# One-hot masks made per feature pair, and PSUM banks shared out anew, in a DLRM tower on one core

## The edit

A part of the lookup work is now one chunk of a pair of features, and no longer two chunks of one feature. Its mask is made by one VectorE operation of 512 columns (before: two of 256); the eleventh feature has no partner and keeps two operations of 256. `onehot` goes through the chunks of both features in turn, each feature in a bank of its own, so that lookups hold four banks; groups and dots have one bank each (two each before), and in the last block they take two of the lookup banks in addition. Ids are loaded in a ring of two pairs (three features before), and the gather indices in four pieces through a ring of two. ScalarE makes the masks of parts 15, 23, 31, 35, 39 and 43 of the first block, and the order of table splits, evictions and groups in that block follows the pairs.

```diff
--- before
+++ after
...
-ACT_FEATURES = [3, 5, 7, 8, 9, 10]
-ACT_PART = PARTS - 1
+ACT_PARTS = [15, 23, 31, 35, 39, 43]
...
-IDB_RING = 3
+IDX_TILES, IDX_RING, IDX_AT = NT // 4, 2, (3, 5)
+IDB_RING = 2
...
-FIRST_GROUPS_AT = {3: 0, 5: 1, 7: 2, 8: 3}
+FIRST_GROUPS_AT = {1: 0, 2: 1, 3: 2, 4: 3}
+FIRST_LO_AT = {8 * (f // 2) + (1, 4)[f % 2]: f for f in range(NO - 1)}
+FIRST_LO_AT[CHUNKS * (PAIRS - 1) - 1] = NO - 1
...
-        tile_ps = pb("tile_ps", [P, 2, 512])
-        onehot_ps = pb("onehot_ps", [P, 2, 512])
-        dots_ps = pb("dots_ps", [P, 2, 512])
+        tile_ps = pb("tile_ps", [P, 1, 512])
+        onehot_ps = pb("onehot_ps", [P, 4, 512])
+        dots_ps = pb("dots_ps", [P, 1, 512])
         mlp_ps = pb("mlp_ps", [P, 2, 512])
...
-        last_quarters = [ps[:, i, 0:BLK] for ps in (tile_ps, onehot_ps) for i in range(2)]
+        def group_bank(n):
+            return onehot_ps[:, 0, :] if n >= LAST_GROUP and n % 2 == 1 else tile_ps[:, 0, :]
+        def unit_bank(n):
+            return onehot_ps[:, 1, :] if n >= UNITS * LAST and n % 2 == 1 else dots_ps[:, 0, :]
+        last_quarters = [tile_ps[:, 0, 0:BLK]] + [onehot_ps[:, i, 0:BLK] for i in (0, 2, 3)]
...
         def _(sp):
-            def load_idb(b, f):
-                n = lookup(b - 1, f)
+            def load_idb(b, v):
+                n = pair(b - 1, v)
                 if n >= IDB_RING:
-                    sp.wait_ge(mask_ready, dve_masks(FIRST_PARTS + PARTS * (n - IDB_RING + 1)))
-                sp.dma_start(idb[:, n % IDB_RING, :],
-                             ids_onehot[f:f + 1, b * BLK:(b + 1) * BLK].broadcast_to([P, BLK])
-                             ).then_inc(idb_in[n % IDB_RING], 16)
+                    last = n - IDB_RING + 1
+                    sp.wait_ge(mask_ready, dve_masks(FIRST_PARTS * (last // PAIRS + 1) + CHUNKS * (last % PAIRS)))
+                for f in range(2 * v, min(2 * v + 2, NO)):
+                    sp.dma_start(idb[:, n % IDB_RING, f % 2 * BLK:(f % 2 + 1) * BLK],
+                                 ids_onehot[f:f + 1, b * BLK:(b + 1) * BLK].broadcast_to([P, BLK])
+                                 ).then_inc(idb_in[n % IDB_RING], 16)
...
-            def act_mask(f):
-                n = PARTS * f + ACT_PART
-                slot = masks_at[mask_slot(n)][0:VP]
+            def act_mask(k):
+                v, i = part_pair(k)
+                slot = masks_at[mask_slot(k)][0:VP]
                 act.wait_ge(cmp_ready, 1)
-                act.wait_ge(first_idb_ready, f // 2 + 1)
-                if mask_before(n) > 0:
-                    act.wait_ge(mask_used, mask_before(n))
-                for c in range(PART):
-                    at = ACT_PART * PART + c
-                    far = nc.scalar.activation(slot[:, c, :], first_idb[f][0:VP, :], ACT.Abs,
-                                               bias=cmp[0:VP, at:at + 1], scale=-1.0)
+                act.wait_ge(first_idb_ready, v + 1)
+                if mask_before(k) > 0:
+                    act.wait_ge(mask_used, mask_before(k))
+                if 2 * v + 1 < NO:
+                    far = nc.scalar.activation(slot.rearrange("p c b -> p (c b)"), first_idb[v][0:VP, :], ACT.Abs,
+                                               bias=cmp[0:VP, i:i + 1], scale=-1.0)
+                else:
+                    for f, at, c in part_pieces(k):
+                        far = nc.scalar.activation(slot[:, c, :], first_idb[v][0:VP, 0:BLK], ACT.Abs,
+                                                   bias=cmp[0:VP, at:at + 1], scale=-1.0)
                 far.then_inc(act_distance, 1)
-                act.wait_ge(act_distance, act_masks(f))
+                act.wait_ge(act_distance, act_masks(k))
                 nc.scalar.activation(slot, slot.bitcast(f32), ACT.Relu, bias=1.0, scale=-1.0
...
                 nc.scalar.copy(samples[b % 2][:, :, NG + a:NG + z],
-                               onehot_ps[:, pair(b, v) % 2, 0:(z - a) * BLK].rearrange(
-                                   "p (k b) -> p b k", k=z - a)
+                               onehot_ps[:, pair(b, v) % 2 * 2:pair(b, v) % 2 * 2 + z - a, 0:BLK].rearrange(
+                                   "p k b -> p b k")
                                ).then_inc(onehot_ps_empty, 1)
...
                 nc.scalar.copy(samples[b % 2][:, q * P:(q + 1) * P, at:at + GROUP],
-                               tile_ps[:, n % 2, :].rearrange("p (k b) -> p b k", k=GROUP)
+                               group_bank(n).rearrange("p (k b) -> p b k", k=GROUP)
                                ).then_inc(tile_ps_empty, 1)
...
                 nc.scalar.copy(dst[:, :, at:at + UNIT_Q],
-                               dots_ps[:, u % 2, 0:UNIT_Q * FEATURES].rearrange("p (c j) -> p j c", c=UNIT_Q)
+                               unit_bank(UNITS * b + u)[:, 0:UNIT_Q * FEATURES].rearrange("p (c j) -> p j c", c=UNIT_Q)
                                ).then_inc(dots_ps_empty, 1)
...
                     empty_ids(f + 2)
-                if f in ACT_FEATURES:
-                    act_mask(f)
-                if f > 0 and f % 2 == 0:
-                    empty_onehot(0, f // 2 - 1)
-                if f - 1 in FIRST_GROUPS_AT:
-                    empty_group(0, FIRST_GROUPS_AT[f - 1])
+                if f % 2 == 0 and f >= 4:
+                    empty_onehot(0, f // 2 - 2)
+                    if f // 2 - 2 in FIRST_GROUPS_AT:
+                        empty_group(0, FIRST_GROUPS_AT[f // 2 - 2])
+                if f % 2 == 1 and f >= 5:
+                    act_mask(ACT_PARTS[f // 2 - 2])
+            for k in ACT_PARTS[3:5]:
+                act_mask(k)
+            empty_onehot(0, PAIRS - 2)
+            empty_group(0, FIRST_GROUPS_AT[PAIRS - 2])
+            act_mask(ACT_PARTS[5])
             empty_onehot(0, PAIRS - 1)
...
         def _(dve):
-            def masks(b, f, h):
-                k = lookup(b - 1, f)
-                if h == 0 and b == 0:
-                    dve.wait_ge(first_idb_ready, f // 2 + 1)
-                if h == 0 and b > 0:
-                    dve.wait_ge(idb_in[k % IDB_RING], 16 * (k // IDB_RING + 1))
-                ids = first_idb[f] if b == 0 else idb[:, k % IDB_RING, :]
-                n = PARTS * lookup(b, f) + h
+            def masks(b, k):
+                v, i = part_pair(k)
+                if i == 0 and b == 0:
+                    dve.wait_ge(first_idb_ready, v + 1)
+                if i == 0 and b > 0:
+                    dve.wait_ge(idb_in[v % IDB_RING], idb_landed(b, v))
+                ids = first_idb[v] if b == 0 else idb[:, v % IDB_RING, :]
+                n = FIRST_PARTS * b + k
                 if mask_before(n) > 0:
                     dve.wait_ge(mask_used, mask_before(n))
-                for c in range(PART):
-                    at = h * PART + c
-                    made = nc.vector.tensor_scalar(masks_at[mask_slot(n)][0:VP, c, :], ids[0:VP, :],
-                                                   cmp[0:VP, at:at + 1], None, ALU.is_equal)
+                slot = masks_at[mask_slot(n)][0:VP]
+                if 2 * v + 1 < NO:
+                    made = nc.vector.tensor_scalar(slot.rearrange("p c b -> p (c b)"), ids[0:VP, :],
+                                                   cmp[0:VP, i:i + 1], None, ALU.is_equal)
+                else:
+                    for f, at, c in part_pieces(k):
+                        made = nc.vector.tensor_scalar(slot[:, c, :], ids[0:VP, 0:BLK],
+                                                       cmp[0:VP, at:at + 1], None, ALU.is_equal)
                 made.then_inc(mask_ready, 1)
...
-            for f in range(NO):
-                for h in range(PARTS):
-                    if not by_act(0, f, h):
-                        masks(0, f, h)
-                    if f > 0 and h == PARTS // 2 - 1:
-                        split_lo(f - 1)
-            split_lo(NO - 1)
+            for k in range(FIRST_PARTS):
+                if not by_act(0, k):
+                    masks(0, k)
+                if k in FIRST_LO_AT:
+                    split_lo(FIRST_LO_AT[k])
...
         def _(pe):
-            def onehot(b, f, h):
-                n = pair(b, f // 2)
-                if f % 2 == 0 and h == 0 and n >= 2:
+            def onehot(b, k):
+                v, i = part_pair(k)
+                n = pair(b, v)
+                if i == 0 and n >= 2:
                     pe.wait_ge(onehot_ps_empty, n - 1)
-                if b == 0 and h == 0:
-                    pe.wait_ge(lo_ready, f + 1)
-                out = onehot_ps[:, n % 2, f % 2 * BLK:(f % 2 + 1) * BLK]
-                k = PARTS * lookup(b, f) + h
-                if by_act(b, f, h):
-                    pe.wait_ge(act_mask_ready, act_masks(f))
+                m = FIRST_PARTS * b + k
+                if by_act(b, k):
+                    pe.wait_ge(act_mask_ready, act_masks(k))
                 else:
-                    pe.wait_ge(mask_ready, dve_masks(k + 1))
-                for c in range(PART):
```

(120 more changed lines are left out.)

1 line of the change is left out of this document (added).

## What the kernel has to compute

```python
e = jnp.stack([tbl_0[ids[:, 0]], tbl_1[ids[:, 1]], ..., tbl_26[ids[:, 26]]], axis=1)   # 2048 x 27 x 128
dot = jnp.einsum('bnd,bmd->bnm', e, e)                 # 27 x 27 dot products per sample
z = dot.reshape(2048, 27 * 27)[:, idx]                 # the 351 pairs i < j
h = jnp.concatenate([z, dense_ctx], axis=1)            # 367 columns
h = jnp.maximum(h @ W_top1 + b_top1, 0.0)              # 512
h = jnp.maximum(h @ W_top2 + b_top2, 0.0)              # 256
y = h @ W_top3                                         # 2048 x 1
```

## Baseline

| | before |
|---|---|
| median of 3 runs | 364.83 us (364.73 to 365.16) |
| profiled execution, own time | 365.72 us |
| its span in the profile | 363.9 us |
| TensorE matmul busy | 333.6 us (92%) |
| TensorE weight load busy | 311.5 us (86%) |
| VectorE busy | 257.9 us (71%) |
| ScalarE busy | 143.8 us (40%) |
| GpSimd busy | 251.8 us (69%) |
| mean granted TensorE clock | 0.991 of full |

### Profiler output for the unedited kernel

The page is one execution under the profiler, slowest core; times in us unless marked ns, Lnnn a source line. Parts: engine busy times, 40 slices in busy tenths (PEclk is TensorE's granted clock), DMA queues, the critical chain, the costliest instruction groups (busy, mean ns, idle before and its releaser), DMA issues.

```text
span 363.9 us, 14567 instructions
## 1 busy us (share of the span) xinstructions
PE 333.6 (92%) x6379; PEld 311.5 (86%) x6379; DVE 257.9 (71%) x789; ACT 143.8 (40%) x260; POOL 251.8 (69%) x270
## 2 busy tenths in 40 slices
PE   2877899879999999999999999999999999987866
PEld 2766789778999989999999999999999999976865
DVE  6999759687876779676876778767966677722122
ACT  5567824523333434333333343342333332344212
POOL 5777777777777777777777777777777777771210
PEclk9999999989999999999999999999999999999989
DMA  7995284337535563437444654346533754343510
GB/s 202 259 252 140 58 216 105 90 83 173 141 82 104 128 159 103 87 98 165 135 84 100 148 156 98 87 113 149 130 86 92 166 139 94 73 109 92 94 31 0
DMA packets 52595, 43.86 MB, mean 121 GB/s; under 512 B 33272, under 2 KB 46634, under 8 KB 52533
## 3 DMA queue, kind: packets, MB, share of 16 engines
q1 hardware_dynamic: 40191, 23.54, 27.8%
q0 software_dynamic: 8448, 17.05, 20.0%
q10 hardware_dynamic: 3894, 2.34, 2.2%
HBM read 36.93 MB, written 5.98 MB: 118 GB/s over the span
## 4 chain that ended last, share of the span: by engine, by line
PE 80%; DVE 10%; DMA 3%; issue 3%; ACT 2%; SPq 1%; POOL 0%; DVEq 0%
PE onehot_ps L757 24%; PE onehot_ps L758 20%; PE dots_ps L784 13%; PE tile_ps L768 7%; PE mlp_ps L790 4%; PE mlp_ps L791 4%; PE mlp_ps L792 4%; DVE mask L627 4%; DVE tab_lo L633 3%; DMA zT<-dots_dram 2%; DVE h_hi L627 1%; DVE h_lo L627 1%; PE mlp_ps L839 1%; DMA dots_dram<-dots 1%; ACT emb L465 1%
## 5 line engine op out<-in xcount | busy, mean ns | idle before, releaser
L423 POOL DMA_INDIRECT rows<-tbl,idx x256 | 246.9, 965 | 80.3 <-issue 75.6
L627 DVE TENSOR_SCALAR mask<-idb,cmp 125x256 fp32r<-125x256 int32 x616 | 191.3, 382 | 36.8 <-PE onehot_ps L758 33.9
L757 PE MATMUL onehot_ps<-mask,tab_hi 125*128 125x256 f32 x666 | 172.6, 297 | 10.4 <-DVE tab_lo L633 6.4
L758 PE MATMUL onehot_ps<-mask,tab_lo 125*128 125x256 f32 x666 | 165.4, 286 | 0.0
L757 PEld LDWEIGHTS onehot_ps<-mask,tab_hi 125*128 125x128 f32 x666 | 128.8, 193 | 15.0 <-DVE tab_lo L633 7.6
L758 PEld LDWEIGHTS onehot_ps<-mask,tab_lo 125*128 125x128 f32 x666 | 129.2, 194 | 0.0
L474 ACT COPY emb<-tile_ps 128x512 f32<-128x512 f32 x64 | 43.0, 673 | 51.0 <-PE tile_ps L768 45.3
L784 PEld LDWEIGHTS dots_ps<-emb 128*27 128x27 f32 x4096 | 45.0, 104 | 18.3 <-issue 15.7
L465 ACT COPY emb<-onehot_ps 128x512 f32<-128x512 f32 (+1 forms) x48 | 38.1, 794 | 54.9 <-PE onehot_ps L758 54.8
L784 PE MATMUL dots_ps<-emb 128*27 128x27 f32 x4096 | 54.3, 192 | 5.3 <-issue 3.5
L768 PE MATMUL tile_ps<-ident,rows 128*128 128x128 f32 x256 | 38.8, 273 | 0.0
(11 more groups left out here) (82 smaller groups left out, 244.6 us busy)
## 6 DMA issues: line engine op xcount, KB each, us to landing
idb<-ids_onehot SPq DMA_DIRECT2D x77, 128.0 KB
dots_dram<-dots SPq DMA_DIRECT2D x28, 182.2 KB
emb<-tbl SPq DMA_DIRECT2D x11, 448.0 KB
rows<-tbl,idx POOLq DMA_INDIRECT x256
zT<-dots_dram ACTq DMA_DIRECT2D x12, 117.0 KB
zT<-dots_dram ACTq DMA_DIRECT2D x6, 104.0 KB
emb<-tbl SPq DMA_DIRECT2D x11, 52.0 KB
dots_dram<-dots SPq DMA_DIRECT2D x6, 91.1 KB
```

The costliest lines, as they stand in the source:

```text
L423: nc.gpsimd.indirect_dma_start(rows[:, n % RING, i, :], None, tables[feature][:, :], bass.IndirectOffsetOnAxis(idx[:, at:at + 1], 0)).then ...
L627: made = nc.vector.tensor_scalar(masks_at[mask_slot(n)][0:VP, c, :], ids[0:VP, :], cmp[0:VP, at:at + 1], None, ALU.is_equal)
L757: nc.tensor.matmul(out, tab_hi[0:VP, f, at, :], ones, start=(at == 0), stop=False)
L758: done = nc.tensor.matmul(out, tab_lo[0:VP, f, at, :], ones, start=False, stop=(at == CHUNKS - 1))
```

## Timing with the edit

The edit cost 6.2% of the run time.

| | before | after |
|---|---|---|
| median | 365.0 us (4 runs, 364.73 to 366.24) | 387.31 us (4 runs, 386.32 to 388.33) |
| ratio | | 1.062, 95% interval 1.057 to 1.067 |
| span of the profiled execution | 363.9 us | 384.4 us |
| VectorE busy | 257.9 us | 204.5 us |
| GpSimd busy | 251.8 us | 275.4 us |

What follows compares the result with a forecast made beforehand. TensorE was taken to set the time from about 50 us to the last block, leaving only the first stage to change: -0.7 - 1.0 + 1.2 + 0.2 = about -0.3 us, so 364.5 us, range 362.9 to 366.3.

Steps and rivals of the forecast that it cites:

- Step 1: From about 50 us to the last block: TensorE sets the time, busy 44.90 of 45 us and 49.91 of 50.
- Step 2: After 50 us: cheaper masks gain nothing, as lookups, transposes and dots stay; 565 ns for 512 columns against 584 for two of 256.
- Step 3: First stage, VectorE's chain until the first dots at 44.86 us: -0.7 - 1.0 + 1.2 + 0.2 = about -0.3 us.
- counter-case: Block 0: ScalarE falls behind, low splits gate whole pairs, first dots 1.5 us later, 366.3 us; slower by over 0.2%: 0.28.
- Step 4: Groups and dots: one bank each should be free, as a unit's lookups lie between two uses.

## Afterwards

### Why the prediction was wrong

It gave 364.5 us with a range of 362.9 to 366.3; the kernel took 387.31.

**The main cause.** The 512-column mask operation lengthens GpSimd's gather instructions, and GpSimd had no time to spare. Put alone into the kernel before (with one operation writing both masks of a part, so that the second chunk's own mask is left out), it took 384.95 us (1.056 times) and raised the gathers from 965 to 1045 ns; taken alone out of the changed kernel, it brought 387.31 down to 373.07 us and the gathers from 1057 to 960 ns. The form matters, and not the length alone: with a sum written out beside the mask, the same 512 columns took 742 ns instead of 481, the gathers went back to 970 ns, and the kernel took 377.41 us.

Two other readings of the trace are not the main cause. TensorE's mean granted clock was lower in the changed kernel (0.969 against 0.991 before), but with the width alone it was 0.987, and that kernel was still 5.6% slower. The transfers behind the gathers took longer as well: from the end of a gather instruction to the end of its last packet it is about 7.8 us before and 8.0 us after (medians from 45 to 330 us, worked out by counting 33 packets to a gather in order). But it is 8.5 us in the changed kernel with masks of 256 columns, where TensorE never waited for rows.

What the delay follows is read from the times alone. A gather that began 95 to 200 ns after the start of a plain mask operation ended 0.82 us (median) after that operation ended, at 128, 256, 384 and 512 columns alike, while 30 gathers in the same place beside the summing operation took 945 ns (median). What joins the two engines, and why the two forms differ, was not shown. That the mean stays at 960 to 965 ns with masks of 256 columns, or of 384 and 128, comes from how seldom a gather begins in that place there, 10 of 225 gathers in the kernel before against 57 of 214 after, and not from a weaker tie to the end of the operation.

**Step 1, what bounds the kernel: this step failed.** It said that TensorE sets the time from 50 us on, since it is busy 44.90 of 45 us. It is, but a second engine kept the same pace. A gather instruction is 0.945 us (median) and 0.30 us of issue, 1.25 us in all; a block has 32 of them, which is 40.0 us, and the blocks before went by at about 40.3 us (gathers 32 apart start at 87.4, 127.6, 167.8 and 208.1 us). GpSimd waited for TensorE only 2.1 us in the whole kernel (the list of waits of the kernel before: us in total, times, longest):

```profile
POOL rows L423 <- PE tile_ps L768: 2.1, 7, 0.3
```

It read as 69% busy because the 0.30 us between gathers does not count as busy, so that its 75.6 us of "issue" looked like idle time. With gathers at 1022 ns (mean from 45 to 330 us) a block of 32 is 32 x (1.022 + 0.305) = 42.5 us, and the blocks after go by at 42.2 to 42.9 us (gathers 32 apart at 141.7, 184.4, 226.6 and 269.4 us). The wait that the prediction had no term for is TensorE's for gathered rows: 20.6 us in 11 waits in the changed kernel, 21.0 us in 17 with the width alone, none before.

**Step 2, the masks are off the path and only get cheaper.** The direction was right and the size wrong. I put 512 columns at 565 ns against 584 for two of 256, by a slope of 1.1 ns a column taken from a subtraction (1024 columns in 1240 ns). Masks take half of that, 134 ns for 256 columns more: they start 396 ns apart against 2 x 262 = 524, so a part saves about 130 ns and not 19. With the width alone changed, the first dots did start at 41.9 us instead of 44.9. But the 512 columns in the plain form are also what hurt, with gathers at 1057 ns: the sum has no term for what a longer operation of that form does to GpSimd, and gives no reason for leaving it out.

**Step 3, the first stage, forecast at -0.3 us.** The first dots came at 47.9 us, 3.1 later than before. The prediction had VectorE's masks and splits set this time, and its counter-case had ScalarE fall behind by 1.5 us. Neither did: TensorE had issued the last lookup of the stage at 40.6 us and then stood still for 6.03 us until gathered rows landed (start, duration, operation, idle time before):

```profile
46.93 1.08 PE L821 MATMUL tile_ps<-ident,rows 128*128 128x128 f32 x4 [6.03 <-DMA rows<-tbl,idx]
```

The gathers are up to 2.81 us each where VectorE makes masks and splits back to back (the chain that ended last, start, us, what):

```profile
21.98 2.02 POOL rows L463
24.00 0.30 issue
24.31 2.81 POOL rows L463
27.12 0.30 issue
27.42 2.42 POOL rows L463
```

The gathers that began in the first 45 us cost 11.7 us more than 945 ns each, against 2.5 us before. With masks of 256 columns in the changed kernel the first dots start at 46.4 us, so that the new order of the stage costs 1.6 us by itself, near the 1.5 us of the counter-case, though that it comes from ScalarE is not shown. One term of the sum does not follow from its own figures either: a last mask ready 3.0 us after a pair whose lookups take 1.9 us gives 1.1 us and not 0.2, and the stage then +0.6 us in place of -0.3.

**Step 4, one PSUM bank for groups and one for dots cost nothing: right.** Alone in the kernel before they gave 1.002 times (0.999 to 1.006).

**What stays open.** With masks of 256 columns the changed kernel still took 2.1% longer (1.014 to 1.029), about 8 us. The single banks and the ring of indices, each tried alone, cost nothing. What is left is the ids by pairs in a ring of two, the order of SyncE's loads and stores (the dots of a block are now stored in one run, before in two halves with loads of ids between), and the order of the first stage. The trace points at the first two, VectorE waiting 10.0 us for ids in 5 waits against 1.6 us once before, GpSimd 10.2 us for indices in 3 waits against 2.6 us once, and TensorE 4.9 us for masks against 3.1, and at 1.6 us in the first stage; none of it was isolated.

### What to carry to other kernels

Before trusting that one engine bounds a stretch, work out the pace of every engine from start to start, issue time included, and compare it with the period of the loop: an engine shown 69% busy was the second one at the limit. When a VectorE operation like this mask gets wider and GpSimd issues DMAs beside it, look at the duration of those DMA instructions first: here it went from 965 to 1057 ns. A mask of 384 columns beside one of 128 kept the gathers at 965 ns, one of 512 did not, so the width is worth a trial before the operations are merged. Look at the single meetings too, and not at the mean alone: a mean that has not moved can hide a delay that is there and seldom met.

### What the runs showed of the hardware that was not expected

- A gather that begins 95 to 200 ns after the start of a plain mask operation ends 0.82 us (median) after that operation ends, at 128, 256, 384 and 512 columns alike. An undisturbed gather takes 0.945 us, so by this estimate a mask operation that ends within 0.13 us of the gather's start costs it nothing, and each later nanosecond is lost in full. Beside the summing form, 30 gathers in the same place had a median of 945 ns.
- The mean hides this up to 384 columns: gathers took 965 ns (mean) beside operations of 256 columns, 965 ns beside 384 and 128, and 1057 ns beside 512. All 57 gathers that began 95 to 200 ns after the start of a 512-column operation took over 1 us, but only 5 of the 29 that began within about 0.1 us of its start. Beside masks of 256 columns 10 gathers of the kernel before began in that place, of which 5 took over 1 us, against 147 within 0.1 us.
- VectorE pays too, and this seems to be what keeps short masks out of the way. In the kernel before, masks of 256 columns that started 0.2 to 0.3 us after the start of a gather took 342 ns (117 masks, median), those that started 0.5 to 0.6 us after it 547 ns (109 masks). Four masks at 262 ns and one such delay of 0.2 us make 1.25 us, the pace of the gathers, so that VectorE falls in step with them: 112 of 225 gathers began within 20 ns after the start of a mask, where they are not delayed (median 945 ns). With 512 columns only 8 of 214 began so. That this step is the reason is read from the traces and was not tested by a run.
- TensorE's clock fell during or after some of its waits for rows. In the kernel after, the granted clock is 0.50 from 43.90 to 50.60 us, beside the wait of 6.03 us that ended at 46.93 us. TensorE waited 2.6 us until 189.84 us, and from 190.50 to 194.00 us the granted clock is 0.52. The lookups there start 0.21 us apart where they otherwise start 0.12 apart (first the stretch, then the chain that ended last, start, us, what). After a wait of 1.25 us that ended at 146.44 us the clock stayed at 1.00, and the kernel before, with no waits for rows, has a stretch at 0.50 too, from 74.80 to 78.20 us.

```profile
190.50:194.00 3.50, 3.50 (x77) 3.44 (x77) 1.50 (x4) 1.00 (x2) 2.58 (x4) 0.52 0.20 49
...
191.79 0.22 PE onehot_ps L808
192.00 0.21 PE onehot_ps L807
192.21 0.21 PE onehot_ps L808
```
